# Integer cross attention: queries beside zeros, 128-row score products, one of two issued twice, values' products nine units behind

## What was changed

The queries of a tile are now laid out twice, in two tiles of their own: in one the even heads' columns stand with zeros in place of the odd heads', in the other the reverse. GpSimd clears these tiles (two sets) once at the start of the stage and then writes only the live halves, one query tile at a time, inside the loop of units. The sync engine issues two DMA transposes for each query tile where there was one. A score product contracts over all 128 rows, the keys' tile as a whole, with the other head's rows zero on the queries' side. The first of a unit's two products is issued twice, to the same place with the same operands. The values' products come nine units behind the scores (seven before), and what follows them comes two or three units later as well.

```diff
-        qx, kx = big_a.bitcast(BF16), big_b.bitcast(BF16)
+        kx = big_b.bitcast(BF16)
...
-        qt_ = [c.take(H // 2 * P, BF16) for _ in range(2)]
+        cz, cx = Cut(big_b), Cut(big_a, 2048)
+        qt_ = [[k.take(H // 2 * P, BF16) for _ in range(2)] for k in (c, cz)]
+        qx = [[cx.take(H // 2 * P, BF16) for _ in range(2)] for _ in range(2)]
...
-        def query_slots(i):
-            return qx.rearrange("p (i r e s c) -> p i r e s c", r=H // 2, i=NT, e=2, s=4)[:, i]
+        def query_slots(i, e):
+            return qx[i % 2][e].rearrange("p (r e s c) -> p r e s c", r=H // 2, e=2, s=4)[:, :, e]
...  tensor
-            for n in range(N + 14):
+            for n in range(N + 17):
                 if n < N:
                     i, h = at(n)
-                    r = slice(64 * (h % 2), 64 * (h % 2) + 64)
...
-                    for c in range(2):
-                        ins = products(t, wide[n % 3][:, c * 512:(c + 1) * 512], [(qt_[i % 2][r, h // 2 * P:(h // 2 + 1) * P], kt[h // 2][r, c * 512:(c + 1) * 512])])
+                    for c in (0, 0, 1):
+                        ins = products(t, wide[n % 3][:, c * 512:(c + 1) * 512], [(qt_[i % 2][h % 2][:, h // 2 * P:(h // 2 + 1) * P], kt[h // 2][:, c * 512:(c + 1) * 512])])
                     ins.then_inc(*scored.up(s, n))
-                if 0 <= n - 7 < N:
-                    u = n - 7
+                if 0 <= n - 9 < N:
+                    u = n - 9
...
-                if (i := ended_at(n - 10)) is not None:
+                if (i := ended_at(n - 12)) is not None:
                     t.wait_ge(*(yield normed_o, s, i))
...
-                if (i := ended_at(n - 12)) is not None:
+                if (i := ended_at(n - 15)) is not None:
                     t.wait_ge(*(yield o_t_a, s, i))
...
-                if (b := batch_ended_at(n - 19)) is not None:
+                if (b := batch_ended_at(n - 22)) is not None:
...  vector: the tile's end at n - 10 and n - 16 (were n - 8 and n - 13)
...  scalar
-                if (b := batch_ended_at(n - 17)) is not None:
-
-                    a.wait_ge(*(yield q_t_d[b % 2], s, b))
+                if (b := batch_ended_at(n - 20)) is not None:
...  gpsimd
             yield from norm_gpsimd(s, [3])
+            for of_tile in qx:
+                for one in of_tile:
+                    g.memset(one, 0.0).then_inc(*gs.up())
+            g.wait_ge(*gs.now())
...
-            def spread(b):
-                g.wait_ge(*(yield vs, s, "q", b))
-                for i in range(TB):
-                    g.tensor_scalar(query_slots(b * TB + i), pairs(qi[b], i).rearrange("p r e (o c) -> p r e o c", o=1).broadcast_to([P, H // 2, 2, 4, HD]),
+            def spread(i):
+                g.wait_ge(*(yield vs, s, "q", i // TB))
+                if i >= 2:
+                    g.wait_ge(*(yield q_t_d[i % 2], s, i - 2))
+                for e in range(2):
+                    g.tensor_scalar(query_slots(i, e), pairs(qi[i // TB], i % TB)[:, :, e].rearrange("p r (o c) -> p r o c", o=1).broadcast_to([P, H // 2, 4, HD]),
                                     127.0, -127.0, ALU.min, ALU.max).then_inc(*gs.up())
...
-            for b in range(1, NB):
-                yield from spread(b)
+            yield from spread(1)
             for n in range(N):
...
+                if n % H == 10 and n // H + 2 < NT:
+                    yield from spread(n // H + 2)
...
-                if (b := batch_ended_at(n - 8)) is not None:
+                if (b := batch_ended_at(n - 13)) is not None:
                     yield from norm_gpsimd("l1f", [b])
...
         def turn_queries(i):
-            sp.dma_start(qt_[i % 2].rearrange("p (r q) -> p r q", r=H // 2), qx[:, i * 1024:(i + 1) * 1024], transpose=True).then_inc(*q_t_d[i % 2].up(s, i))
+            for to, from_ in zip(qt_[i % 2], qx[i % 2]):
+                sp.dma_start(to.rearrange("p (r q) -> p r q", r=H // 2), from_, transpose=True).then_inc(*q_t_d[i % 2].up(s, i))
...  sync
-                if h == 4 and i + 1 < NT:
-                    sp.wait_ge(*(yield gs, s, "spread", (i + 1) // TB))
+                if h == 5 and i + 1 < NT:
+                    sp.wait_ge(*(yield gs, s, "spread", i + 1))
                     if i:
                         sp.wait_ge(*(yield scored, s, i * H - 1))
+                    else:
+                        for pr in range(2):
+                            sp.wait_ge(*(yield k_t_d[pr], s))
                     turn_queries(i + 1)
```

More of the change, by code:

```diff
@@ L1686, in vector @@
                     v.tensor_scalar(mx[:, z:z + 1], mx[:, z:z + 1], nsq[:, z:z + 1], LN255, ALU.mult, ALU.add).then_inc(*neg_max.up(s, n))
-                if (i := ended_at(n - 8)) is not None:
-                    v.wait_ge(*(yield exped, s, n - 8))
+                if (i := ended_at(n - 10)) is not None:
+                    v.wait_ge(*(yield exped, s, n - 10))
                     v.reciprocal(rl[i % 2], ls[:, i * H:(i + 1) * H]).then_inc(*vs.up())
                     v.wait_ge(*vs.now())
-                    v.wait_ge(*(yield mixed, s, n - 8))
+                    v.wait_ge(*(yield mixed, s, n - 10))
                     if i >= 2:
@@ L1694, in vector @@
                     v.tensor_tensor(heads(oc[i % 2]), heads(out_bank(i)[:, 0:D]), each(rl[i % 2]), ALU.mult).then_inc(*normed_o.up(s, i))
-                if (i := ended_at(n - 13)) is not None:
+                if (i := ended_at(n - 16)) is not None:
                     v.wait_ge(*(yield gs, s, "bias", i))
@@ L1736, in scalar @@
             yield MEET
-            for n in range(N + 11):
-                if (b := batch_ended_at(n - 17)) is not None:
-                    a.wait_ge(*(yield q_t_d[b % 2], s, b))
+            for n in range(N + 13):
+                if (b := batch_ended_at(n - 20)) is not None:
                     yield from norm_scalar("l1f", big_a, None, [b], both=True)
-                if (b := batch_ended_at(n - 20)) is not None:
+                if (b := batch_ended_at(n - 23)) is not None:
                     yield from turned_scalar("l1f", b, odd_bank)
@@ L1766, in second_rest @@
                 gs.all(s, "rest", b)
-            def spread(b):
-                g.wait_ge(*(yield vs, s, "q", b))
-                for i in range(TB):
-                    g.tensor_scalar(query_slots(b * TB + i), pairs(qi[b], i).rearrange("p r e (o c) -> p r e o c", o=1).broadcast_to([P, H // 2, 2, 4, HD]),
+            def spread(i):
[4 more added lines that the diff above has]
+                    g.tensor_scalar(query_slots(i, e), pairs(qi[i // TB], i % TB)[:, :, e].rearrange("p r (o c) -> p r o c", o=1).broadcast_to([P, H // 2, 4, HD]),
                                     127.0, -127.0, ALU.min, ALU.max).then_inc(*gs.up())
-                gs.all(s, "spread", b)
+                gs.all(s, "spread", i)
             yield from second_rest(0)
```

## The program it belongs to

```python
def _L1_xattn_ref(x, cond, Wq, bq, Wkv, bkv, Wp, bp):
    H, hd = 16, 16
    q = (x @ Wq + bq).reshape(1, B * N, H, hd)              # B * N = 1024
    kv = (cond @ Wkv + bkv).reshape(1, -1, 2, H, hd)
    k, v = kv[:, :, 0], kv[:, :, 1]
    q, k, v = (transpose(q * scale), transpose(k), transpose(v))   # (0, 2, 1, 3)
    q = _fq_sym(q, axis=-1)      # round(x / s) clipped to +-127, times s = max|x| / 127
    k = _fq_sym(k, axis=-1)
    v = _fq_sym(v, axis=2)
    attn = softmax(einsum('bhqd,bhkd->bhqk', q, k))
    attn = _fq_unsigned(attn, axis=-1)   # round(x / s) clipped to 0..255, s = max / 255
    out = einsum('bhqk,bhkd->bhqd', attn, v).transpose(0, 2, 1, 3).reshape(B, N, C)
    return out @ Wp + bp
```

## The kernel as it stood

| what | us |
|---|---|
| median of 3 runs | 1649.34 |
| lowest, highest | 1638.38, 1650.1 |
| the profiled execution, its own time | 1643.9 |
| its span | 1642.6 |
| TensorE, VectorE, ScalarE, GpSimd busy | 1428.1, 1096.7, 796.2, 752.1 |
| mean granted TensorE clock, share of full speed | 0.891 |
| first and last start of the 128 exponentials (line 1748) | 617.8, 823.6 |

### One profiled run, no edit

One profiled execution on the slowest core, in us unless ns is written; L12 is line 12 of the kernel. 1 busy time (PEld: TensorE's weight loads), 2 busy tenths in 40 slices (PEclk: granted clock), 3 DMA queues, 4 the chain that ended last, 5 costly groups with the idle time before them and its releaser, 6 DMA issues. The chain is left out here.

```text
span 1642.6 us, 25782 instructions
## 1 busy us (share of the span) xinstructions
PE 1428.1 (87%) x8360; PEld 1030.2 (63%) x8360; DVE 1096.7 (67%) x2831; ACT 796.2 (48%) x2003; POOL 752.1 (46%) x1214
## 2 busy tenths in 40 slices
PE   6999997889999988999999698556888777789999
PEld 4666764578888852333377587434666555568887
DVE  6877776357677669889845735675866588954222
ACT  3444442143434358788721624456777477741111
POOL 3888882056656646766712122434656423320000
PEclk9999997899999995555599899769999989999999
DMA  7000002100000016555450000020423264310000
GB/s 274 26 8 8 1 1 77 45 15 7 1 8 1 1 27 116 92 98 85 89 197 1 0 1 0 4 109 15 64 53 60 45 154 108 61 14 1 7 7 13
DMA packets 168836, 77.87 MB, mean 47 GB/s; under 512 B 156928, under 2 KB 161408, under 8 KB 167552
## 3 DMA queue, kind: packets, MB, share of 16 engines
q1 hardware_dynamic: 168704, 76.23, 19.9%
HBM read 37.40 MB, written 1.05 MB: 23 GB/s over the span
## 5 line engine op out<-in xcount | busy, mean ns | idle before, releaser
L101 PE MATMUL banks<-normed_t,arena_a 128*128 128x256 f32 x1120 | 257.3, 385 | 2.5 <-PEq L3667 2.5
L464 POOL TENSOR_TENSOR lut_weights<-lut_weights,arena_b 128x536 f32<-128x536 f32 x128 | 181.5, 1418 | 122.3 <-DVE arena_b L454 113.1
L101 PEld LDWEIGHTS banks<-normed_t,arena_a 128*128 128x128 f32 x1120 | 215.3, 193 | 33.0 <-issue 3.1
L596 POOL TENSOR_SCALAR work<-work,small 128x256 f32<-128x256 f32 (+1 forms) x384 | 175.1, 474 | 41.8 <-DVE small L588 41.8
L101 PE MATMUL banks<-arena_a 64*128 64x512 bf16 (+1 forms) x384 | 163.4, 545 | 16.4 <-ACT arena_a L1748 8.4
L1748 ACT ACTIVATE arena_a<-banks,work 128x1024 uint8<-128x1024 f32 x128 | 154.0, 1204 | 42.3 <-DVE work L1686 36.0
L1684 DVE TENSOR_REDUCE work<-banks 128x1 f32<-128x1024 f32 x128 | 155.4, 1214 | 19.5 <-PE banks L101 19.4
L1787 POOL TENSOR_SCALAR arena_a<-arena_a 128x1024 bf16<-128x1024 uint8 x128 | 132.3, 1045 | 55.0 <-DMA arena_a<-arena_a 54.8
L107 PE MATMUL banks<-identity,work 128*128 128x128 f32 x1000 | 139.1, 281 | 19.7 <-ACT work L541 6.2
L576 ACT ACTIVATE work<-banks,small 128x256 f32<-128x256 f32 (+1 forms) x258 | 114.8, 453 | 69.0 <-DVE small L563 55.4
L107 PEld LDWEIGHTS banks<-identity,work 128*128 128x128 f32 x1000 | 115.7, 144 | 41.9 <-issue 15.2
(11 more groups left out here) (467 smaller groups left out, 3187.7 us busy)
## 6 DMA issues: line engine op xcount, KB each, us to landing
arena_a<-in_L3f_wg SPq DMA_DIRECT2D x8, 512.0 KB, 3.9
arena_b<-in_lut_idx SPq DMA_DIRECT2D x8, 268.0 KB, 3.2
arena_b<-in_L_wqn SPq DMA_DIRECT2D x4, 512.0 KB, 10.2
arena_b<-in_L_wo SPq DMA_DIRECT2D x4, 512.0 KB, 13.0
arena_a<-in_L_wq SPq DMA_DIRECT2D x1, 2048.0 KB, 7.5
arena_a<-in_L_wo SPq DMA_DIRECT2D x1, 2048.0 KB, 12.5
arena_a<-arena_a SPq DMA_TRANSPOSE x128, 2.5
arena_b<-in_L2f_gv SPq DMA_DIRECT2D x1, 2048.0 KB, 7.9
```

What stands on the lines that cost most here:

```text
L101: ins = t.matmul(out, lhs_t, rhs, start=start and i == 0, stop=stop and i == n - 1)
L464: g.tensor_tensor(o, o, lut_t[j % 2], ALU.add).then_inc(*summed.up(c * LUT + j))
L596: ins = g.tensor_scalar(e[:, c], e[:, c], A.rl[n % 2][:, 2 * hh + i:2 * hh + i + 1], 0.0, ALU.mult, ALU.add)
```

## Measured

New time over old: 0.9925, so faster.

| | kernel before | changed kernel |
|---|---|---|
| median us (runs) | 1646.81 (20) | 1634.59 (20) |
| lowest, highest us | 1637.55, 1652.73 | 1620.66, 1643.76 |
| profiled execution: time, span us | 1643.9, 1642.6 | 1630.49, 1629.2 |
| mean granted clock of it | 0.891 | 0.952 |
| first to last start of the 128 exponentials, us | 617.8 to 823.6: 205.8 | 616.1 to 813.1: 197.0 |

The ratio is 0.9925, 95% interval 0.9904 to 0.9946: 12 us, or 0.75%, faster. In the two profiled executions 8.8 of 13.4 us lie between the first and the last exponential, 1.7 ahead of them and 2.9 behind.

A forecast was written before the change was run, and what follows sets the result against it. VectorE, at 1.43 us a unit, was to set the pace once TensorE's clock rose. 19 us off the stage and 1 to 2 after it, less 2 to 3 of costs, gave 1630 us, range 1614 to 1664.

The forecast's parts named there:

- 1 to 2 behind it: After the stage: the clock, 0.86 there before, is already up, which saves 1 to 2 us more.
- middle case: In the stage: a clock that comes and goes, between 2.4 and 1.2 GHz, with a stage of 190 to 205 us.
- I expect the granted clock to rise: TensorE in the stage: all rows in use and half as many products again lift 1.2 to 2.4 GHz, 0.96 us a unit.
- That removes 19 us: In the stage: VectorE runs nearly without gaps, so the stage falls from 206 to about 187 us.
- with some gaps left: VectorE in the stage: its busy share makes 183 us of the 206; gaps that remain bring the stage to about 187.
- a longer drain: A cost, counted with the doubled query transposes and GpSimd's clearing of four query tiles: together 2 to 3 us.
- 1.26 us of the sync queue each: Sync queue: a doubled query transpose, one more per tile, counted within the 2 to 3 us of costs.
- beside the bottleneck: Why transposes, clearing and drain together cost only 2 to 3 us: most of that work runs alongside the bottleneck.

## Review

### Why the prediction was right in number and wrong in its reasons

**Forecast 1630 us, 1614 to 1664; measured 1634.6.** The direction was right, and the size nearly: 12 us faster than the 1646.8 us of the kernel before, where the forecast's terms come to about 18 (19 from the stage, 1 to 2 behind it, less 2 to 3 of cost). The outcome held likeliest, over 1% faster (0.54), did not come; 0.75% lies in "within 1%" (0.26). What came is closest to the forecast's middle case, a clock that comes and goes and a stage of 190 to 205 us: the stage took 197.0. That the number fits so well is partly luck, for the main cause named was not the main cause, and the forecast had counted the true one as a small cost.

**The main cause is the later places: the values' products two units further behind the scores, and the tile's end two or three units later.** Two edits show it. The later places alone, at the old clock of 0.50, took the kernel to 0.9946 of its time (0.9919 to 0.9972): VectorE's waits for TensorE fell from 17.9 to 14.0 us, since TensorE no longer stood for the widened bytes and for the output's copy. With the rest of the change and the old places the kernel took 1642.9 us, 0.9993 of the kernel before (0.9959 to 1.0026): no gain that can be told from none, with the clock at 0.96. The whole change is 0.9925. So taking the places back loses 0.68%, about 11 us, and taking the rest back (0.9946 against 0.9925) 0.21%, which the two intervals don't tell from nothing.

**The rest is a gain and costs that nearly cancel.** With the third product alone taken out the kernel took 1641.0 us, 0.9982 of the kernel before: 0.57% lost, so the third product and the steadier clock pay. What the rows and the doubled transposes bring without it, beside the later places alone (0.9946), is a loss of 0.36% that the intervals don't tell from nothing. With six of the added transposes left out the kernel took 1628.4 us, against 1638.0 for the later places alone in the same set of runs, with seven of its ten runs below the fastest of the other's: there is a gain beyond the places. How much of it the added transposes take back isn't settled, since that kernel and the changed one are 0.9909 and 0.9925 of the kernel before, with intervals that overlap.

**"I expect the granted clock to rise": right.** 0.50 became 0.93 to 1.00. With the products cut back to 64 rows TensorE was busy 50.00 of 50 us and stayed at 0.50; with 128 rows but no third product the mean was 0.66. A unit of TensorE took 1.01 us, 0.96 forecast.

**"That removes 19 us", from the clock: the step that failed.** It took for granted that VectorE would run nearly without gaps once TensorE was short. Its waits for TensorE fell only from 17.9 to 10.5 us in the profiled executions, and 3.9 of these 7.4 came with the places alone. The stage less these waits is 187.9 us before and 186.5 after, so the forecast's 187 was a stage without any such wait, and not one "with some gaps left". A chain took the room: the doubled query transposes delay the byte transposes; ScalarE then waits for a buffer (7.0 us), TensorE stands, and the clock falls, in the two longest cases for 6.8 us. With six of the second transposes left out the kernel took 1628.4 us and the stage 192.1 instead of 197.0, VectorE's waits 4.8 us. The forecast of 187 us for the stage was not reached even then.

**"a longer drain", 2 to 3 us of cost with the query transposes and the clearing: wrong in sign for the places.** The prediction read the later places as nothing but a tail. The waits of the kernel before spoke for them: TensorE's products stood 7.3 us for GpSimd's bytes and 2.1 us for ScalarE's copy, and both waits are gone with the later places. (The 67.5 us of the weight loads' idle time did not speak for them: 61.0 stayed.) A longer tail is not seen: from the last exponential to the end the changed kernel took 816.1 us against 819.0, 2.9 less, where the clock alone was to give 1 to 2.

**The doubled query transpose, "1.26 us of the sync queue each", "beside the bottleneck": the size was right, the place was wrong.** The queue issues a transpose in about 1.33 us, 18 of them in 23.9 us; an undisturbed tile of the changed kernel takes 24.1 us (677.24 to 701.32 between two query turns). A queue so full leaves little room to make up a delay of 2.6 us within a tile.

**What stays open.** The traces of single executions credit the rows and the third product with more than the medians do: with the old places the profiled stage was 199.7 us against 205.8 before, yet the medians of 12 runs against 23 differ by 0.9 us; and set against the changed kernel's 197.0 that stage is only 2.7 us longer, where the times are about 11 us apart. The times outside the stage moved by several us between executions of different kernels (the first exponential between 615.3 and 623.0 us; the mean granted clock from 860 to 1600 us between 0.92 and 0.94, though the change doesn't touch that work), so one trace can't settle 3 us. Beside the places the rest of the change is worth about 3 us by the ratios and 6 by the medians, neither told from nothing, and 6 to 10 us with six transposes left out, which is work that the kernel needs. Which of the moved places makes their gain was not tried.

### What to carry to other kernels

In a software pipeline that lies near several limits at once, price the distance between producer and consumer as an item of its own, by the consumer's own waits for it in the table of waits (here TensorE's 7.3 and 2.1 us, not the idle time of its weight loads); it can be most of the gain of a change that looks to be about something else. A faster engine off the bottleneck is worth only the waits that it ends, and the transfers added to make it faster count against the queue's slack over a whole period (here 23.9 us of 24.1), not against the bottleneck's busy time. Split such a bundle into its parts, each alone and each taken back, before crediting any: one part can pay for another, as the third product here pays for what came with the rows.

### What the runs showed of the hardware that was not expected

- Products from 64 rows left TensorE at 0.50 through a stage in which it was busy 233.9 of 235.6 us; those from 128 rows didn't. Two products of 128 rows a unit gave 0.66 on the mean of the stage, three 0.95.
- TensorE stood for 2.46 us up to 659.65, and the clock was 1.00 from 656 to 659 us, 0.50 from 659.0 to 665.8, and 1.00 again from 665.9. "TensorE: Matmul & The Clock Gate" of the Trainium skill describes this (HAM oscillation): a wait for a DMA lets the clock fall, and the work behind it starts slow. The trace agrees in kind: TensorE stood for ScalarE, which waited for a DMA, and three products then took 1.46 us instead of 0.82.
- The sync queue takes 1.26 to 1.35 us for each DMA transpose while it has more to issue (six in 8.11 us).
- Over the 20 timed runs of the changed kernel the time follows the mean granted clock, 1620.66 us at 0.957 and 1643.76 us at 0.942. But so it does in the kernel before, whose stage is at 0.50 all through in its trace (1635.29 us at 0.898, 1656.51 us at 0.887), so this scatter can't be put down to the clock in the stage.
